# A recurrence and mixture-of-experts layer: residual chunks and projection weights in turns, conv history a tile ahead, rank products in one run, last results read ahead of the norm

## The diff under test

1. The residual chunks and Wo's chunks wait for each other: chunk 0 of the residual, Wo 1, chunk 1, Wo 2, chunk 2, chunk 3. Before, all four residual chunks and Wo 1 and 2 were issued together. `add_bo` runs 4 units ahead of the adds, going over to 8 from unit 12 on; before it ran 8 ahead from the start.
2. The three history columns of the convolution are copied for tile ci+1 while tile ci is handled, and two of the four weight sums ahead of the recurrence products of p = 0 are made a tile earlier.
3. In the gate/up tiles the block product M7 of tile m+1 is issued at the end of tile m, M3 of tile m-1 just ahead of it, and the tile's rank products follow in one run. VectorE and ScalarE are put in an order to fit: `close_up` of tile m-1 is at the top of tile m, and `silu0` and `silu1` come later.
4. In the last stage VectorE puts off the normalisation of token tile tp-1 until it has read the results of tile tp.

```diff
--- before.py
+++ after.py
@@ -281,6 +281,10 @@
         ys = YS[:].rearrange("p (t n) -> p t n", n=D)
         for c in range(4):
             cs = slice(c * H2, (c + 1) * H2)
+            if c > 0:
+                e.wait_ge(S["XK%d" % (c - 1)], 16)
+            if c in (1, 2):
+                e.wait_ge(S["WO%d" % (c % 2)], 32)
             e.dma_start(out=ys[:, :, cs], in_=xk[:, :, cs]).then_inc(S["XK%d" % c], 16)
         e.wait_ge(S["pO"], 32)
         z0 = self.bgf(O_G, 64)
@@ -607,8 +612,7 @@
     def gate_up_pe(self, e, i):
         S, XE = self.S, self.XE
         ex = i >= 2
-        b11, b21, b22 = XE, XE[:, 8 * TW:], XE[:, 8 * TW + H2:]
-        t3, t3s = (XE[:, H2:], TW) if ex else (self.bg(O_T3A, 4096), H2)
+        b11, b21 = XE, XE[:, 8 * TW:]
         for m in range(KI):
             n = i * KI + m
             a, b, c, d = self.quad_banks(m)
@@ -640,33 +644,10 @@
             if m == 0:
                 e.wait_ge(S["dT2"], 4 + 8 * max(0, i - 1))
             self.blk(e, b, self.sw(n, 1), self.bg(O_T2, 4096), H2, True, True).then_inc(S["pM6"], 1)
-            if m > 0:
-                self.m3(e, i, m - 1)
             if m == 0:
-                if i == 0:
-                    e.wait_ge(S["dO"], 31)
-                elif i == 1:
-                    e.wait_ge(S["aSS"], 1)
-                else:
-                    e.wait_ge(S["dAW"], i - 1)
-                    e.wait_ge(S["dQB"], i - 1)
-                e.wait_ge(S["dT3"], 1 + 8 * max(0, i - 1))
-            elif m == 1:
-                if i == 0:
-                    e.wait_ge(S["aTE"], 8)
-                    e.wait_ge(S["dTE"], 8)
-                else:
-                    e.wait_ge(S["dY"], i * 16)
-            else:
-                e.wait_ge(S["dH0"], n - 1)
-            e.wait_ge(S["dS"], 4 * n + 3)
-            mm = self.blk(e, c, wu, t3, t3s, True, not ex)
-            if ex:
-                if m > 0:
-                    self.r12(e, i, m - 1)
-                mm = e.matmul(c, self.bg(O_QB + m * 128, 128, 64, 128), self.bg(O_AW + H2, H2, 64, 128),
-                              start=False, stop=True)
-            mm.then_inc(S["pM7"], 1)
+                self.m7(e, i, 0)
+                if ex:
+                    self.r22(e, i, 0)
             e.wait_ge(S["aS1"], n + 1)
             mm = self.blk(e, a, wg[:, 1024:], b21, TW, True, not ex)
             if not ex:
@@ -680,13 +661,54 @@
             if m == 0:
                 e.wait_ge(S["dT4"], 1 + 8 * max(0, i - 1))
             mm = self.blk(e, c, wu[:, 1024:], self.bg(O_T4, 4096), H2, True, not ex)
+            if not ex:
+                mm.then_inc(S["pM4"], 1)
+            if m > 0:
+                self.m3(e, i, m - 1)
+            if m < KI - 1:
+                self.m7(e, i, m + 1)
             if ex:
-                mm = e.matmul(c, self.bg(O_QB + m * 128, 128, 64, 128), self.bg(O_AWN, H2, 64, 128),
-                              start=False, stop=True)
-            mm.then_inc(S["pM4"], 1)
-            if ex:
+                if m > 0:
+                    self.r12(e, i, m - 1)
+                if m < KI - 1:
+                    self.r22(e, i, m + 1)
                 e.matmul(a, self.bg(O_QB + m * 128, 128, 0, 64), self.bg(O_AW, H2, 0, 64),
                          start=False, stop=True).then_inc(S["pM2"], 1)
+                e.matmul(c, self.bg(O_QB + m * 128, 128, 64, 128), self.bg(O_AWN, H2, 64, 128),
+                         start=False, stop=True).then_inc(S["pM4"], 1)
+
+    def m7(self, e, i, m):
+        S, XE = self.S, self.XE
+        n = i * KI + m
+        ex = i >= 2
+        t3, t3s = (XE[:, H2:], TW) if ex else (self.bg(O_T3A, 4096), H2)
+        if m == 0:
+            if i == 0:
+                e.wait_ge(S["dO"], 31)
+            elif i == 1:
+                e.wait_ge(S["aSS"], 1)
+            else:
+                e.wait_ge(S["dAW"], i - 1)
+                e.wait_ge(S["dQB"], i - 1)
+            e.wait_ge(S["dT3"], 1 + 8 * max(0, i - 1))
+        elif m == 1:
+            if i == 0:
+                e.wait_ge(S["aTE"], 8)
+                e.wait_ge(S["dTE"], 8)
+            else:
+                e.wait_ge(S["dY"], i * 16)
+        else:
+            e.wait_ge(S["dH0"], n - 1)
+        e.wait_ge(S["dS"], 4 * n + 3)
+        nu = FIDX["u%d_%d" % (i, m)]
+        mm = self.blk(e, self.quad_banks(m)[2], self.fslot(nu), t3, t3s, True, not ex)
+        if not ex:
+            mm.then_inc(S["pM7"], 1)
+
+    def r22(self, e, i, m):
+        c = self.quad_banks(m)[2]
+        e.matmul(c, self.bg(O_QB + m * 128, 128, 64, 128), self.bg(O_AW + H2, H2, 64, 128),
+                 start=False, stop=True).then_inc(self.S["pM7"], 1)
 
     def m3(self, e, i, m):
         S = self.S
@@ -904,15 +926,18 @@
             for m in range(KI):
                 n = i * KI + m
                 a, b, c, d = self.quad_banks(m)
+                if m > 1:
+                    self.silu1(e, n - 2, m - 2)
                 e.wait_ge(S["pM1"], n + 1)
                 if n >= 1:
                     e.wait_ge(S["dC11"], n)
                 e.activation(self.snap_m1(), a, AF.Copy).then_inc(S["aS1"], 1)
                 if m > 0:
-                    self.silu1(e, n - 1, m - 1)
-                e.wait_ge(S["dC11"], n + 1)
-                e.activation(self.bg(O_GH + m * TW, H2), a, AF.Silu).then_inc(S["aG0"], 1)
-            self.silu1(e, i * KI + KI - 1, KI - 1)
+                    self.silu0(e, n - 1, m - 1)
+            n, m = i * KI + KI - 1, KI - 1
+            self.silu1(e, n - 1, m - 1)
+            self.silu0(e, n, m)
+            self.silu1(e, n, m)
             if i == 0:
                 self.gating_act(e)
         for tp in range(4):
@@ -948,6 +973,11 @@
         e.wait_ge(S["aBE"], 2 * q + 1)
         e.activation(YS[:, E_:E_ + TW], YS[:, E_:E_ + TW], AF.Exp, scale=0.5).then_inc(S["aBE"], 1)
 
+    def silu0(self, e, n, m):
+        S = self.S
+        e.wait_ge(S["dC11"], n + 1)
+        e.activation(self.bg(O_GH + m * TW, H2), self.quad_banks(m)[0], AF.Silu).then_inc(S["aG0"], 1)
+
     def silu1(self, e, n, m):
         S = self.S
         e.wait_ge(S["dC12"], n + 1)
@@ -999,8 +1029,12 @@
                 n = p * KH + ci
                 rin = Y_RIN + (ci % 2) * 1032
                 ua = Y_UA + (ci % 2) * TW
+                if ci == 0:
+                    e.tensor_copy(YS[:, rin:rin + 3], HST[:, 0:3]).then_inc(S["dHI"], 1)
+                if ci + 1 < KH:
+                    nrin = Y_RIN + ((ci + 1) % 2) * 1032
+                    e.tensor_copy(YS[:, nrin:nrin + 3], HST[:, ci * 3 + 3:ci * 3 + 6]).then_inc(S["dHI"], 1)
                 e.wait_ge(S["aR"], n + 1)
-                e.tensor_copy(YS[:, rin:rin + 3], HST[:, ci * 3:ci * 3 + 3]).then_inc(S["dHI"], 1)
                 e.wait_ge(S["aC"], n + 1)
                 e.wait_ge(S["dHI"], n + 1)
                 for j in (1, 2):
@@ -1017,8 +1051,10 @@
                 if p == 0 and ci >= KQ:
                     e.wait_ge(S["dU"], ci + 1)
                     self.rec_t_ops(e, 0, ci - KQ)
+                if p == 0 and ci == 17:
+                    self.rec_s_ops(e, 0, (0, 1))
                 if p == 0 and ci == 18:
-                    self.rec_s_ops(e, 0, (0, 1, 2, 3))
+                    self.rec_s_ops(e, 0, (2, 3))
             e.wait_ge(S["dU"], (p + 1) * KH)
             if p == 1:
                 for j in range(KQ):
@@ -1028,7 +1064,7 @@
             for ci in range(KH + 1):
                 self.rec_quad_dve(e, p, ci, nxt)
         e.wait_ge(S["BO"], 16)
-        for u in range(8):
+        for u in range(4):
             self.add_bo(e, u)
         pt = P[3][:].bitcast(BF16)
         x3 = self.XE.rearrange("p (k t) -> p k t", t=TW)
@@ -1039,8 +1075,9 @@
             e.wait_ge(S["pO"], u + 1)
             e.wait_ge(S["dBO"], u + 1)
             e.tensor_add(YS[:, yo:yo + H2], pb, YS[:, yo:yo + H2]).then_inc(S["dO"], 1)
-            if u < 24:
-                self.add_bo(e, u + 8)
+            if u < 28:
+                for v in range(u + 4 + min(4, max(0, u - 12)), min(32, u + 5 + min(4, max(0, u - 11)))):
+                    self.add_bo(e, v)
             e.wait_ge(S["dO"], u + 1)
             e.bn_stats(ST[:, (t * 4 + c) * 6:(t * 4 + c) * 6 + 6], YS[:, yo:yo + H2]).then_inc(S["dST"], 1)
             if c == 3:
@@ -1231,25 +1268,30 @@
             n = i * KI + m
             a, b, c, d = self.quad_banks(m)
             U, V, SN = self.snap_u(n), self.snap_v(n), self.snap_m1()
+            if m > 1:
+                self.c12(e, n - 2, m - 2)
+            if m > 0:
+                self.close_up(e, n - 1, m - 1)
+            if m > 1:
+                self.h1(e, n - 2, m - 2)
             e.wait_ge(S["aS1"], n + 1)
             e.wait_ge(S["pM6"], n + 1)
             e.tensor_add(U, b, SN).then_inc(S["dU2"], 1)
-            if m > 0:
-                self.h0(e, n - 1, m - 1)
-            if m < KI - 1:
-                self.s_ops(e, i, m + 1, (0, 1))
+            if m > 1:
```

(55 more changed lines are left out.)

## The program it belongs to

```python
def layer(x, Wl, Wr, conv_w, Wa, Wi, lam, Wo, bo, gate_weight, experts, shared):     # x: (4, 2048, 2048) f32
    # gated linear recurrence, width 2560
    left = gelu(x @ Wl + bl)
    u = causal_conv4(x @ Wr + br, conv_w) + conv_b             # needs 3 earlier positions of each channel
    r, i = sigmoid(u @ Wa + ba), sigmoid(u @ Wi + bi)          # 2560 x 2560 each
    log_a = -8 * softplus(-lam) * r
    h = scan(h_t = exp(log_a) * h_{t-1} + sqrt(1 - exp(2 * log_a)) * (i * u))
    x1 = layernorm(x + (left * h) @ Wo + bo)                   # Wo: 2560 x 2048
    # 8 experts (inner 1408) of rank-corrected linears, and one shared MLP (inner 2816 = 2 x 1408)
    soft, scalar = gating(softmax(x1 @ gate_weight.T), top 6)
    def fused(x, W, qa, qb, scale, w):
        return x @ W.T + scale * einsum(einsum(x, qa), qb, w)  # 64 rank columns in all
    for f in range(8):
        xe = x1 + w @ mask_up[f].T
        y += scalar[f] * fused(silu(fused(xe, gate_W[f])) * fused(xe, up_W[f]), down_W[f])
    sh = (silu(x1 @ sg.T) * (x1 @ su.T)) @ sd.T
    return layernorm(x1 + y + sh)
```

## The kernel as it stood

| what | value |
|---|---|
| time, median of 3 runs | 3641.07 us |
| the profiled execution, its own time | 3638.77 us |
| its span (slowest core, core 6) | 3637.2 us |
| TensorE matmul busy | 3535.8 us, 97% |
| VectorE / ScalarE busy | 2266.3 us, 62% / 756.9 us, 21% |
| chain that ended last | PE 90%, DVE 4%, DMA 3%, issue 1%, ACT 1% |
| L469 (projection) waits for VectorE L1041 | 33.5 us, 2 times, longest 30.8 |
| L418 (x @ Wr, x @ Wl) waits for DMA | 18.0 us weights, 4.4 us input |
| L545 and L508 (start of the recurrence products) wait for ScalarE L885 and L868 | 6.7 us and 2.9 us |
| L603 (gate/up blocks) idle, in all | 7.8 us over 6,160 matmuls |
| one VectorE add of 128x512 f32 from PSUM (L1243) | 691 ns |
| last 37 us (3600 to 3637) | PE 20.0 busy, DVE 22.1, ACT 12.6 |

### Profiler output for the unedited kernel

One profiled execution on the slowest core, in us unless ns is written; L12 is line 12 of the kernel. 1 busy time (PEld: TensorE's weight loads), 2 busy tenths in 40 slices (PEclk: granted clock), 3 DMA queues, 4 the chain that ended last, 5 costly groups with the idle time before them and its releaser, 6 DMA issues.

```text
span 3637.2 us, 46903 instructions; the slowest of 8 cores (3625.9 to 3637.2 us)
## 1 busy us (share of the span) xinstructions
PE 3535.8 (97%) x16616; PEld 1533.1 (42%) x16616; DVE 2266.3 (62%) x3289; ACT 756.9 (21%) x934; POOL 314.8 (9%) x591
## 2 busy tenths in 40 slices
PE   7899999999996999999999999999999999999998
PEld 3344444444442444444444444444444444444443
DVE  3788866149974665556656656566565665665655
ACT  2256653136650311110100101001001010010011
POOL 1000000000000000010001001100011011000100
PEclk9999999999998999999999999999999999999999
DMA  7567645566658254654465455644554556445543
GB/s 124 89 92 111 88 72 77 77 97 88 88 83 183 62 91 69 105 89 82 84 128 94 80 114 101 133 80 86 122 95 82 111 102 134 84 86 116 95 79 125
DMA packets 106481, 354.23 MB, mean 97 GB/s; under 512 B 11536, under 2 KB 12816, under 8 KB 104208
## 3 DMA queue, kind: packets, MB, share of 16 engines
q0 software_dynamic: 82736, 296.39, 49.5%
q1 hardware_dynamic: 23520, 54.85, 5.0%
HBM read 633.92 MB, written 13.63 MB: 178 GB/s over the span
## 4 chain that ended last, share of the span: by engine, by line
PE 90%; DVE 4%; DMA 3%; issue 1%; ACT 1%; DVEq 0%; POOL 0%; ACTq 0%; SPq 0%; POOLq 0%
PE P L603 36%; PE P L727 21%; PE P L508 16%; PE P L418 8%; PE P L469 3%; PE P L826 2%; DVE YS L1007 1%; DMA YS<-xtok 1%; PE P L813 1%; PE P L743 1%; DMA BIG<-xt 1%; DMA BIG<-wstream 1%; PE P L703 1%; PE P L684 1%; ACT YS L872 1%
## 5 line engine op out<-in xcount | busy, mean ns | idle before, releaser
L603 PE MATMUL P<-BIG 128*128 128x512 bf16 x6160 | 1366.3, 380 | 7.8 <-DVE BIG L1243 2.9
L603 PEld LDWEIGHTS P<-BIG 128*128 128x128 bf16 x6160 | 587.7, 98 | 737.2 <-issue 56.9
L727 PE MATMUL P<-BIG 128*128 128x512 bf16 x3520 | 794.1, 379 | 0.5 <-DVE BIG L1289 0.5
L727 PEld LDWEIGHTS P<-BIG 128*128 128x128 bf16 x3520 | 338.4, 98 | 416.7 <-issue 18.5
L418 PE MATMUL P<-BIG 128*128 128x512 bf16 x1920 | 419.7, 382 | 22.4 <-DMA BIG<-wstream 18.0
L365 POOL DMA_DIRECT2D BIG<-wstream x340 | 180.8, 538 | 2191.2 <-PE P L688 1014.9
L1313 DVE SCALAR_TENSOR_TENSOR YS<-P,STT,YS 128x512 f32<-128x512 f32 x256 | 180.3, 746 | 256.6 <-PE P L743 256.4
L508 PE MATMUL P<-BIG 128*128 128x512 bf16 x1380 | 315.6, 380 | 4.6 <-ACT YS L868 2.9
L418 PEld LDWEIGHTS P<-BIG 128*128 128x128 bf16 x1920 | 188.6, 98 | 252.9 <-issue 29.7
L910 ACT ACTIVATE BIG<-P 128x512 f32<-128x512 f32 x110 | 65.1, 592 | 789.1 <-PE P L603 789.1
L508 PEld LDWEIGHTS P<-BIG 128*128 128x128 bf16 x1380 | 135.2, 98 | 169.5 <-issue 8.4
(11 more groups left out here) (182 smaller groups left out, 3046.0 us busy)
## 6 DMA issues: line engine op xcount, KB each, us to landing
BIG<-wstream POOLq DMA_DIRECT2D x368, 512.0 KB, 6.9
BIG<-wstream POOLq DMA_DIRECT2D x84, 640.0 KB, 7.3
BIG<-x1t SPq DMA_DIRECT2D x56, 512.0 KB, 21.7
BIG<-wstream POOLq DMA_DIRECT2D x40, 384.0 KB, 9.5
BIG<-xt POOLq DMA_DIRECT2D x8, 1024.0 KB, 15.4
YS<-xtok SPq DMA_DIRECT2D x4, 2048.0 KB, 42.7
out<-YS SPq DMA_DIRECT2D x8, 1024.0 KB, 4.9
BIG<-wstream POOLq DMA_DIRECT2D x6, 1280.0 KB, 21.8
```

Source lines behind the costliest of these rows:

```text
L603: mm = e.matmul(bank, w[:, k * 128:(k + 1) * 128], x[:, k * stride:k * stride + H2], start=(start and k == 0), stop=(stop and k == 7))
L727: mm = e.matmul(pb, self.bg(O_GH + k * TW + t * 128, 128), self.fslot(n)[:, (k - DK[j][0]) * H2:(k - DK[j][0] + 1) * H2], start=(k == 0), ...
```

## Forecast, written ahead of the run

TensorE, busy 97% of the span with the chain of waits 90% its own, was taken as the bound. 3641 - 25 - 11 - 2 + 3 = 3606 us, 3604 with the clock's part; 8 in 10 between 3586 and 3624.

## On the chip

Run time stayed within half a per cent, down by 0.41%.

The change made the kernel 0.4% faster: the ratio of the times is 0.9959, 95% interval 0.9951 to 0.9968, about 15 us of 3641.07. The profiled execution has a span of 3620.0 us against 3637.2, and the cores' spans run from 3612.1 to 3620.0 against 3625.9 to 3637.2. In some executions of any of these kernels the cores of one die run at a lower granted clock and take longer; the ratios leave such executions out, and where a profiled execution is one, the cores of the other die are compared.

The account below looks back on a forecast made before the run.

Parts of the forecast that it names:

- The first residual chunk: Output projection: alone, the 2.1 MB chunk should land in 8 to 10 us, leaving TensorE waiting 3 to 5 us.
- a new wait for Wo 1: Output projection: Wo 1's 2.6 MB take some 16 us, partly covered by two units, a wait of about 6 us.
- taking turns between the residual's chunks and Wo's weights: Output projection: TensorE's 33.5 us of waits become about 10, 24 us won.
- The clock's 3 us: Output projection: perhaps 3 us more won if the slower matmuls behind the long gap go.
- The conv history: Start of the recurrence products: two transitions with waits of 6.7 and 2.9 us shorten by 2 us together.
- The rank products: Expert gate/up tiles: one run of four saves 0.1 to 0.2 us in 80 of 88 tiles, say 11 us.
- later VectorE adds ahead of M3: Head of each down stage: two more VectorE adds of 0.69 us delay M3, partly covered, 3 us lost.
- The last norms: Last stage: the new order of the norms comes out even.
- The way to be slower: Gate/up tiles: TensorE waits 1 us for VectorE in each of 110, 3715 us; slower by over 2% given 0.02.

## Review

### Why the prediction failed

**The direction and three of its mechanisms were right; the sum was not.** The first residual chunk lands in 9 us when it is alone, a new wait for Wo 1 follows, and one run of 64-row matmuls is cheaper than two pairs. But the prediction forecast 37 us less (3604 us), and 15 were measured, about 17 in the profiled executions. The step that failed is the largest: 24 us, with 3 more for the clock, from taking turns between the residual's chunks and Wo's weights in the output projection. What the turns won there was 1 to 3 us.

**The main cause: the residual's third chunk took 42 us to land, and TensorE waited 25.7 us for it.** In the output projection the residual comes in four chunks (0 to 3) and Wo in four more; unit u, of 32, waits until VectorE has added unit u-6. The prediction followed chunk 0 and Wo 1 only, and both went as it said: 9.0 us from issue to VectorE's start where 8 to 10 were forecast, and a new wait of 7.3 us for Wo 1 where about 6 were. It stopped there. The kernel also prefetches six gate/up weight pieces and Wo 3 on the other queue, and the change makes neither wait its turn. Before, the residual's queue was empty 6 us after those prefetches began (1144.3 against 1138.6); after, they were queued at 1112.1 and chunk 2 was issued at 1130.2. The DMA engines took packets of the two queues one for one (148 to 145 in 4 us), so chunk 2's 2 KB packets moved at 74 GB/s beside 4 KB weight packets and 33 GB/s beside 10 KB ones, against 397 alone. Of the 29.5 us won ahead of unit 6, 27.3 were lost in units 16 to 23 and 2.9 between. With the prefetches held until the last chunk had landed, chunk 2, issued at the same time, took under 9 us, those eight units 34.5 us instead of 59 to 62, and cores 0 to 3 ended 26 us earlier. With the turns alone undone, the time was that of the changed kernel within 3 us (ratio to the kernel before 0.9951, interval 0.9929 to 0.9974). That the prefetches are the cause is shown by holding them; that the sharing goes packet by packet is read from the counts.

**The clock's 3 us came back too.** Before, the granted clock was 0.50, which is 1.2 GHz, from 1100 to 1120 us, in the 30.8 us gap, and the matmuls behind it started 0.43 us apart. After, it is 0.50 from 1160 to 1172 us, in the new gap: TensorE had issued nothing since 1149 us. It was 0.78 and 0.83 around the wait for Wo 1 as well. In either kernel 14 weight loads of the projection start about 0.43 us apart instead of 0.22, some 3 us in all. Here moving the gap moved its clock.

**The conv history was mis-sized: 11 us, where 2 were forecast.** The prediction took the two waits at the start of the recurrence products, 6.7 and 2.9 us, for the latency of a chain, of which a copy is a small part. They were the end of a backlog. In the first pass over the sequence the last ten tiles took VectorE and ScalarE 7.70 us each and TensorE 6.9, for the history copy stood in the middle of the chain. So the last sum of the last tile but one started 7.5 us after TensorE had begun the recurrence products, against 0.1 us in the changed kernel. With the copy a tile ahead the pitch is 6.91 us. With the copy alone put back it was 7.71 us, and practically all of the gain went: the stage took 319.0 to 320.9 us, against 319.0 to 320.7 before the change and 308.2 to 309.9 after. The prediction also left the clock out here. The granted clock was 0.57, 0.51 and 0.57 from 170 to 174, 177 to 184 and 187 to 191 us before, and after it was as low (0.57) only from 178 to 182. Twenty weight loads started about 0.43 us apart before and nine after, an estimated 2 us of the 11.

**The rank products won more than forecast, and their price was higher too.** The prediction gave 8 to 16 us, say 11, for one run of 64-row matmuls instead of two pairs, less 3 us for later VectorE adds ahead of M3, a tile's last block product. With the run split again in the new order, the experts took 20 us more, 0.21 us for each run. The prediction had seen 0.11 us in the time that a pair holds TensorE and left the rest to the upper bound; the other 0.1 us lies in the 128-row matmuls beside it, which start over 12.19 us in one stretch and over 12.30 in two. The new order itself costs 10 us of that back: with the run split, an expert's gate/up is 0.4 us slower and its down stage 0.8 us slower than in the kernel before. TensorE's waits for the adds ahead of M3, 5.2 us over all ten down stages, are part of it; where the rest lies is open. Net, the experts gained 10 us, where 8 were forecast. That these are close is luck, for a gain of 20 stood at 11 and a cost of 10 at 3.

**The last norms were not even, but 3 us slower.** The prediction put this part, VectorE reading the last results ahead of the norm, at nothing and gave no reason. From the last weight load to the end it took 17.6 us before and 20.9 after, and 17.3 to 17.9 with that part alone undone. VectorE did finish earlier, 7.9 us behind TensorE instead of 10.2. But the norms feed the output stores, 8.4 MB, and the new order issues the first of them 4 us later against TensorE's end and the last four within 2.3 us. From 3600 to 3615 us the DMA engines are full, and the last store takes 11.3 us to land; before, the stores came in pairs 6.0 us apart and the last one took 6. From the first store to the end it is 24.4 us after and 25.1 before. That the rate of the stores sets the new end is argued from these times; the size of the stores was not varied.

**The way to be slower did not come about.** The prediction feared 1 us of waiting for VectorE in each of 110 reordered gate/up tiles. TensorE does not wait there: the pitch of an expert's tile is 12.73 us, where it was 12.94. The price it named, 3715 us with the residual gaining little, does not come out of its own terms: 110 us on 3606 is 3716 with the residual's 25 us still won, and 3741 without. Two smaller slips changed nothing: 24 and 3 us of its text became 25 and 2 in its sum, and the row at 1082.65 starts with the third residual chunk, for the first was issued at 1081.6.

**The terms add up.** For the slowest core: start and first projection +1.7 (the start alone differs by 3.6 us between the cores of the execution after), recurrence -10.9, output projection +0.7, shared stages +0.5, experts -12.3, tail +3.3, together -17.0 of the 17.2 us between the spans.

### What to carry to other kernels

When transfers are put in turns, list everything else that the queues will hold until the last of them has landed, and not just until the first: a prefetch that used to come after the burst now falls into it. Here a queue of small packets beside one of large packets got a share by packet count, so a critical load in small packets needs the other queue empty or held. A wait at the end of a loop of tiles can be a backlog: compare the pitch of each engine in the loop before pricing it as a latency. At the end of a kernel look at when the first store is issued, and not only at when the computing engine is done.

### What the runs showed of the hardware

Two queues shared the DMA engines packet for packet (148 to 145 and 67 to 65 in 4 us), which cut a load of 2 KB packets from 397 to 33 GB/s beside packets five times as large. On TensorE, one more change from 128-row matmuls to 64-row ones and back cost 0.21 us a tile beyond the work itself, half of it in the matmuls next to the change; two 64-row matmuls on different halves of the array started together (2197.30 both, the next two 0.23 us later). The Trainium skill, page "TensorEngine Tiling (Array Packing)", section "Key Properties", says that changing the tiling mode drains TensorE; the 0.21 us agree with a cost of that kind, and no run here shows a drain itself.
